# First attention of a vision tower: another order of ScalarE's copies and exponentials, and of the deviations in the SP queue

**Profiler page.** The page is one execution under the profiler, slowest core; times in us unless marked ns, Lnnn a source line. Parts: engine busy times, 40 slices in busy tenths (PEclk is TensorE's granted clock), DMA queues, the critical chain, the costliest instruction groups (busy, mean ns, idle before and its releaser), DMA issues. The chain is left out here.

```text
span 3147.9 us, 91697 instructions
## 1 busy us (share of the span) xinstructions
PE 2659.8 (84%) x33498; PEld 1755.8 (56%) x33499; DVE 2007.9 (64%) x3894; ACT 1614.4 (51%) x2625; POOL 1712.8 (54%) x2925
## 2 busy tenths in 40 slices
PE   3996788887888888775999999999999992888887
PEld 2443454444454445442566666666666661777776
DVE  8895777777677767762456666666666663455554
ACT  3553666666666666651555555555555540444443
POOL 3883777676777777762244444444444455333333
PEclk8997999999999999995999999999999995999999
DMA  6321454445554544450111111111211111555554
GB/s 258 113 91 30 142 150 145 150 145 149 145 149 146 159 136 149 145 156 24 28 50 56 57 56 57 56 57 56 91 56 58 56 55 59 175 178 180 176 181 140
DMA packets 218013, 351.29 MB, mean 112 GB/s; under 512 B 65456, under 2 KB 122928, under 8 KB 216496
## 3 DMA queue, kind: packets, MB, share of 16 engines
q1 hardware_dynamic: 200256, 296.83, 31.5%
q0 software_dynamic: 15232, 37.98, 3.3%
q10 hardware_dynamic: 2160, 11.45, 0.9%
HBM read 299.40 MB, written 46.57 MB: 110 GB/s over the span
## 5 line engine op out<-in xcount | busy, mean ns | idle before, releaser
L917 POOL TENSOR_TENSOR lsh_scr<-lsh_scr,lsh_nmb 128x507 f32<-128x507 f32 x512 | 583.8, 1174 | 271.4 <-DMA lsh_nmb<-maxima 267.6
L1439 DVE TENSOR_REDUCE att_nmx<-att_s 128x6 f32<-128x1014 f32 x256 | 310.7, 1214 | 270.4 <-PE att_s L1176 270.2
L736 ACT ACTIVATE lsh_scr<-lsh_scr 128x1014 f32<-128x1014 f32 x256 | 267.9, 1047 | 361.3 <-POOL lsh_scr L917 360.1
L1345 ACT ACTIVATE att_prob<-att_s 128x1014 f32<-128x1014 f32 x256 | 260.2, 1017 | 191.7 <-PE att_s L1176 190.5
L1614 POOL DMA_INDIRECT t_sorted<-att_rows,att_dest x192 | 189.2, 986 | 289.0 <-DVE att_dest L1542 243.3
L1771 POOL DMA_INDIRECT out<-moe_ys,moe_ids x176 | 170.2, 967 | 295.7 <-DVE moe_ys L1871 290.9
L818 DVE SCALAR_TENSOR_TENSOR lsh_scr<-lsh_fac,lsh_s 128x2028 f32<-128x2028 bf16 x128 | 288.2, 2252 | 66.7 <-PE lsh_s L603 66.4
L826 DVE TENSOR_REDUCE lsh_nm<-lsh_scr 128x12 f32<-128x2028 f32 x128 | 290.3, 2268 | 4.4
L752 ACT ACTIVATE lsh_fac<-lsh_s,lsh_col 128x2028 bf16<-128x2028 f32 x128 | 249.8, 1951 | 57.4 <-PE lsh_s L603 55.8
L1808 PE MATMUL moe_y<-hT,moe_hid 128*128 x1408 | 202.5, 287 | 36.4 <-issue 32.4
L229 PE MATMUL tok_pst<-tok_xg,tok_w 128*128 128x384 f32 (+1 forms) x520 | 192.0, 525 | 42.1 <-DMA tok_w<-in_wtok 29.5
(11 more groups left out here) (259 smaller groups left out, 6452.9 us busy)
## 6 DMA issues: line engine op xcount, KB each, us to landing
lsh_nmb<-maxima SPq DMA_DIRECT2D x128, 676.0 KB, 4.3
moe_w<-in_w SPq DMA_DIRECT2D x176, 256.0 KB
lsh_nmb<-maxima SPq DMA_DIRECT2D x256, 169.0 KB, 4.7
moe_xs<-t_sorted SPq DMA_DIRECT2D x176, 129.0 KB
att_rb<-reciprocals SPq DMA_DIRECT2D x64, 338.0 KB
tok_blk<-in_xblk SPq DMA_DIRECT2D x14, 896.0 KB, 4.6
hT<-in_ximg ACTq DMA_DIRECT2D x8, 1352.0 KB, 17.3
tok_pat<-in_xpatch SPq DMA_DIRECT2D x13, 832.0 KB, 6.2
```

What stands on the lines that cost most here:

```text
L736: fn(p[:, 2 * x:2 * x + 2, :], p[:, 2 * x:2 * x + 2, :], ACT.Exp, scale=scale).then_inc(sem("exp"), 1)
L917: nc.gpsimd.tensor_tensor(v, v, nmb[im][:, :, j, :], ALU.add).then_inc(sem("sub"), 1)
L1345: fn(prob[im][:, j:j + 2, :], ps_s[:, j:j + 2, 0:3 * T], ACT.Exp, scale=scale).then_inc(sem("exp"), 1)
L1439: nc.vector.tensor_reduce(nmx[im][:, :, 32 * j + D:32 * j + D + 33:32].rearrange("p x j -> p j x"), ps_s[:, j:j + 2, 0:3 * T].rearrange("p ...
```

**Old kernel.**

| what | value |
|---|---|
| time, median of 3 runs | 3156.43 us (3152.1 to 3158.54) |
| the profiled execution: its time, its span | 3149.75 us, 3147.9 us |
| busy: PE, DVE, ACT, POOL | 84%, 64%, 51%, 54% of the span |
| mean traffic with HBM | 110 GB/s |

**Task.**

```python
h = h + _L0_attn_ref(_layernorm(h, axis=-1), Wq, bq, Wv, bv, hyperplanes)

# _L0_attn_ref(x, ...), 8 heads of 16 features, NH = 5 hyperplanes
q = (x @ Wq + bq).reshape(b_, s_, H, D)
v = (x @ Wv + bv).reshape(b_, s_, H, D)
bits = (einsum('bshe,ey->bshy', concat([q, 1]), hyperplanes) >= 0)
bkt = transpose(einsum('bshy,y->bsh', bits, 2 ** arange(NH)), (0, 2, 1))
scores = einsum('bhid,bhjd->bhij', qh, qh) / sqrt(E)
same = (bkt[:, :, :, None] == bkt[:, :, None, :])
att = softmax(scores * (32 - 2.0 + same), axis=-1)
out = einsum('bhij,bhjd->bhid', att, vh)
```

**Patch.** ScalarE's step takes the copy of the previous pair's numerators (`outputs`) and of the values (`v_copy`) ahead of the first exponential, and the second image's bucket factor (`same`) ahead of the second exponential. In the SP queue the store of the deviations moves from ahead of the variances' load to behind the broadcast of the first image's maxima (`keys_max(s, 1, 0)`), and the broadcast load of the deviations from behind those maxima to behind the load of the reciprocals.

```diff
 def step(s):                       # SP
                     if s.has(1):
                         store_max(s, 0)
-                    if s.has(4):
-                        p = s.mod(4, 2)
-                        sp.wait_ge(sem("rs"), (i + 5) * NEWTON_OPS)
-                        hold(sp, sem("pass"))
-                        after(sp, sem(f"rsb{p}"), 16 * s.half(4))
-                        sp.dma_start(std_dram[p, 0:N2].rearrange("(r c) -> r c", c=VC), rstd[:]).then_inc(sem("std_st"), 16)
                     if s.has(5):
                         sp.wait_ge(sem("vrow"), i + 6)
...
                         keys_max(s, 1, 0)
                     if s.has(4):
                         p = s.mod(4, 2)
-                        sp.wait_ge(sem("std_st"), 16 * (i + 5))
+                        sp.wait_ge(sem("rs"), (i + 5) * NEWTON_OPS)
                         hold(sp, sem("pass"))
-                        after(sp, sem("xh"), i + 3)
-                        sp.dma_start(rsb[p][:], std_dram[p, 0:N2].rearrange("(o c) -> o c", o=1).broadcast_to(
-                            [128, N2])).then_inc(sem(f"rsb{p}"), 16)
+                        after(sp, sem(f"rsb{p}"), 16 * s.half(4))
+                        sp.dma_start(std_dram[p, 0:N2].rearrange("(r c) -> r c", c=VC), rstd[:]).then_inc(sem("std_st"), 16)
                     if s.has(-1):
...
                                     sem(f"rbc{p}"), 16)
+                    if s.has(4):
+                        p = s.mod(4, 2)
+                        sp.wait_ge(sem("std_st"), 16 * (i + 5))
+                        hold(sp, sem("pass"))
+                        after(sp, sem("xh"), i + 3)
+                        sp.dma_start(rsb[p][:], std_dram[p, 0:N2].rearrange("(o c) -> o c", o=1).broadcast_to(
+                            [128, N2])).then_inc(sem(f"rsb{p}"), 16)
                     if s.has(1):
                         store_max(s, 1)
 def step(s):                       # ScalarE
                     if s.has(5):
                         square(s)
+                    if s.has(-1):
+                        outputs(s, -1, 1)
+                    if s.has(1):
+                        v_copy(s)
                     if s.has(0):
                         exponentials(s, 0, 0, 0)
-                    if s.has(-1):
-                        outputs(s, -1, 1)
-                    if s.has(1):
-                        v_copy(s)
+                    if s.has(1):
+                        same(s, 1, 1)
                     if s.has(0):
                         exponentials(s, 0, 0, 1)
-                    if s.has(1):
-                        same(s, 1, 1)
                     if s.has(5):
                         v_row(s)
```

More of the change, by code:

```diff
@@ L785, in step @@
                         square(s)
-                    if s.has(0):
-                        exponentials(s, 0, 0, 0)
                     if s.has(-1):
@@ L792, in step @@
                     if s.has(0):
-                        exponentials(s, 0, 0, 1)
+                        exponentials(s, 0, 0, 0)
                     if s.has(1):
                         same(s, 1, 1)
+                    if s.has(0):
+                        exponentials(s, 0, 0, 1)
                     if s.has(5):
```

**After the run.** New time over old: 1.0134, so slower.

The changed kernel took 3197.2 us (median; 3193.11 to 3202.23) against 3155.24 us for the kernel before, timed beside it: a ratio of 1.0134, with a 95% interval of 1.0115 to 1.0152. It is slower by 42 us.

A forecast was written before the change was run, and what follows sets the result against it. The prediction took a round trip of VectorE and the SP queue, mostly DMA latency, to close each of 64 steps, with no engine full. It summed 16 + 9 - 10 = 15 us less, 3141 us, 8 in 10 between 3108 and 3173.

The forecast's parts named there:

- the last term of the sum: SP queue, second image's maxima's store: comes some 0.6 us later net, counted as 0.15 us a step, 10 us lost.
- 0.94 us of slack: SP queue ahead of the second maxima's store: slack of 45.3 us in the profile before, set against the added waiting and issue.
- the 0.6 us by which the first broadcast goes out earlier: SP queue, first maxima's broadcast: sent about 0.6 us earlier, one deviations issue of 0.48 us and its gap.
- most of it is hidden: SP queue: the second maxima's store already waits behind the same transfers, so only 0.15 us a step of its delay counts.
- The case that the forecast gave as the strongest against it: Maxima's store delay counts in full, 38 us less the 25 gained: 3169 us, slower; chance of slower 0.31.
- 16 us for the numerators' copy: ScalarE's copy no longer stands behind an exponential waiting for GpSimd; denominators' store gains 0.25 us a step, 16 over 64.
- 9 us for the earlier scores: Bucket factor and scores move forward; of 19 us over 64 pairs half counts, as the reciprocal's wait takes over part.
- the DMA round trip: VectorE and SP queue close each step with maxima and denominators stored, awaited and loaded; mostly DMA latency, untouched by ScalarE's order.

**Why the prediction was wrong.**

The forecast was 3141 us, between 3108 and 3173, and faster; the kernel took 3197.2 us, 42 us more than before.

**The main cause** is the place of one small store. The reciprocal standard deviations (1.3 KB) are stored behind the broadcast of the first image's maxima (1 MB in three loads) in the same queue, and so land late. With that store alone put back ahead of the broadcast, and everything else as changed, the kernel took 3142.4 us, a ratio of 0.9984 to the kernel before. Behind the broadcast the store's load could go out only 4.40 us after it, 2.6 us of them waiting; in the run with the store put back, another store, of 10.6 KB right ahead of the same broadcast, was followed by its load after 2.30 us with hardly a wait. Two things wait for its landing. SP waits 2.6 us at a time, 115 us between 600 and 1400 us, and the second image's maxima's store stands behind that wait; it is part of the round trip that closes a step. VectorE waits 44 us in the same stretch before it may overwrite the buffer.

**The step that failed** was the last term of the sum. The forecast saw the deviations' load waiting for its store, and the second maxima's store behind both. It expected 1.5 us more waiting and 0.6 us of issue, against 0.94 us of slack, so 1.2 us, and less the 0.6 us by which the first broadcast goes out earlier the store 0.6 us late; it then judged that "most of it is hidden" behind transfers already in the queue, and counted 0.15 us a step, 10 us. The traces show a wait of 2.6 us where 1.5 was expected. The broadcast went out 0.46 us earlier, near the forecast, but the distance from there to the second maxima's store was 2.04 us longer, so that store was 1.58 us late and not 0.6. The wait behind it was 1.00 us shorter: five eighths of the delay were hidden, where the forecast took three quarters. The net is 0.58 us a step, of which the wait's size is the larger error and the hidden share the smaller. The case that the forecast gave as the strongest against it, 0.6 us on every step, has the right size by luck: it was to be a delay of 0.6 us with nothing hidden, and was one of 1.58 us with 1.00 hidden.

**A term was missing.** The small VectorE operations of the deviations, which wait for the same store because the buffer is single, are not in the sum. That wait is 44 us, and the three operations went from 0.5 to 1.8 us a step. With two buffers in the changed kernel, which takes these away and leaves SP's wait, the ratio to the kernel before fell from 1.0134 to 1.0069, about 20 us and known to some 9 us; by the steps of the traces it is 7 us. The new ScalarE order with the old queue has 0.9982, which leaves about 27 us for SP's part, and 37 us by the traces. SP's wait is the larger of the two by either.

**The gains were too large.** The forecast counted 16 us for the numerators' copy, since the denominators' store waited for it, and 9 us for the earlier scores, half of what it put down to VectorE's waiting for the second image's scores. With the ScalarE order alone the gain was about 6 us (0.9982, interval 0.9968 to 0.9996). The wait that the 16 us were read from did vanish, from 11.8 us to none in the stretch read. But removing the last arrival of two is worth only the distance to the other one, and VectorE's wait for the denominators rose from 51 to 111 us: the DMA round trip, which the forecast itself had named as the limit, took the rest. VectorE's wait for the second image's scores, from which the 9 us were read, fell from 18.0 to 4.9 us, but its wait for the first image's rose from 30.7 to 43.4 us, so the sum stayed.

That waits can't be added up shows in one more pair of runs. In the changed kernel, moving the deviations' load behind the second maxima's store gave 3144.6 us with VectorE's wait still there, and taking that out too gave 3094.4 us: one wait was worth 7 to 20 us beside the other and 50 us without it.

**What to carry to other kernels.**

A small store whose landing somebody waits for belongs ahead of a large load in the queue, not behind it; before it is moved, look for every reader of its semaphore, the engine that reuses its buffer among them. When a wait on a closed chain of DMAs moves, write down each distance of the chain before and after: here +2.04, -1.00 and -0.46 us gave the outcome, where a guess of how much would be hidden did not. A wait that ended last is worth no more than the distance to the next one.

**What the runs showed of the hardware.**

A VectorE operation on 26 x 13 values took 0.15 us or 1.04 us, by whether GpSimd had begun an operation before it. The timelines of two steps of the changed kernel, with L865 and L869 as the first and the last operation of VectorE's guess of the deviations:

```profile
999.23 3.47 POOL L917 TENSOR_TENSOR lsh_scr<-lsh_scr,lsh_nmb 128x507 f32<-128x507 f32 x3 [2.82 <-DMA lsh_nmb<-maxima]
...
999.43 1.04 DVE L865 TENSOR_SCALAR lsh_nbits<-lsh_vc 26x13 int32<-26x13 int32 x1 [1.42 <-DMA deviations<-lsh_rstd]
...
1000.50 1.07 DVE L869 TENSOR_SCALAR lsh_rstd<-lsh_nbits 26x13 int32<-26x13 int32 x1
...
1035.23 0.16 DVE L865 TENSOR_SCALAR lsh_nbits<-lsh_vc 26x13 int32<-26x13 int32 x1 [1.25 <-DMA deviations<-lsh_rstd]
1035.32 0.15 DVE L867 TENSOR_SCALAR lsh_vneg<-lsh_vc 26x13 f32<-26x13 f32 x1
...
1035.43 0.16 DVE L869 TENSOR_SCALAR lsh_rstd<-lsh_nbits 26x13 int32<-26x13 int32 x1
1035.44 3.48 POOL L917 TENSOR_TENSOR lsh_scr<-lsh_scr,lsh_nmb 128x507 f32<-128x507 f32 x3 [4.02 <-DMA lsh_nmb<-maxima]
```

In the first step GpSimd's subtraction, operations of 1.16 us each, began 0.20 us ahead of L865, and L865 and L869 each last about as long as one of them. In the second GpSimd began 0.21 us behind L865, and all three took 0.15 to 0.16 us. Over all steps from 600 to 1400 us, L865 began during an operation of GpSimd 27 times in the changed kernel, with a mean of 0.99 us, and outside one 17 times, at 0.15 to 0.17 us; in the kernel before it never began during one, and took 0.15 us all 43 times. The late store thus moved these operations from GpSimd's idle time into its busy time. The Trainium skill, in "SBUF — State Buffer", section "Who interferes with whom", says that `tensor_scalar` operations of VectorE can enter a mode that takes a pair of ports shared with GpSimd, and that whichever engine issues second is then blocked until the first has finished its instruction; the trace agrees, at 1.04 us against 0.16.

The late landing itself is seen only from the queue: SP waits 2.6 us at a time with the store behind the broadcast, and not at all with it ahead. In "DMA: Bandwidth & Descriptors", section "Queues, rings and completion order", the Trainium skill says that each DMA engine takes the descriptors of a queue's ring in order, and that a semaphore's increment lands only after that engine's earlier writes. The two places of the store agree with this (SP's wait of 115.1 us, and none); no run here looked at a single DMA engine, so that this is why the store lands late is not shown.

The granted clock of TensorE fell along with it. The table by windows for 600 to 1400 us (window and its length, then busy us of PE, PEld, DVE, ACT and POOL with their instructions, granted clock as a mean over its two levels of 2.4 and 1.2 GHz, DMA share, GB/s), kernel before:

```profile
600.00:1400.00 800.00, 651.93 (x9363) 390.72 (x9361) 572.49 (x675) 504.61 (x682) 572.91 (x937) 0.96 0.50 148
```

and the changed kernel:

```profile
600.00:1400.00 800.00, 658.05 (x9075) 392.40 (x9068) 606.85 (x663) 494.68 (x664) 555.28 (x929) 0.92 0.49 144
```

PE is busy for 6 us more with 3% fewer matmuls. How much of the 42 us is this clock and how much the waits that go with it stays open: no run held one of them still. The kernel with two buffers had 0.91 in the same stretch and was 20 us faster than the changed kernel, and the kernel with the store alone put back had 0.93 there and took 3142.4 us, less than the kernel before; so the clock alone does not order the times.
